# Cross-attention block: copies between the exponentials, Q2 and Q3 apart, and K3 in three fp32r passes

## The diff under test

K3 is now computed in three fp32r passes: ScalarE copies wk3 into a high part between K1's and K2's copies, VectorE subtracts to get the low part after the norm. VectorE makes its half of the affine rows of x right after K0's low part, and the low parts of K1 to K3 afterwards. On TensorE, between Q2 and Q3 now stand the transposes of unit 1, the value products of unit 0 and the scores of unit 2; Q2 and Q3 move to banks 0 and 4. On ScalarE the copies of transposes and inverse sums stand after the first two of a unit's four exponentials. On VectorE `invert_sums` moves between the two pairs of `scores_out`. `spread_inverse` comes ahead of `project_c` in the loop. Each hunk of the diff below is shown; only that of the list of semaphore names is left out, which adds `wk3_split_hi` and `wk3_split_lo`.

```diff
@@ -96,7 +96,9 @@
         probs_t = sb("probs_t", [P, 2, GH, KC, P], fp32)
         inv_wide = sb("inv_wide", [P, 2, GH, HD], fp32)
         att = sb("att", [P, QT, G, P], fp32)
-        h_hi, h_lo = [sb(n, [P, 4, LQ], fp32r) for n in ("h_hi", "h_lo")]
+        h_at = at(4 * LQ * 4)
+        wk3_hi = sb("wk3_hi", [P, KT, P], fp32r, h_at)
+        h_hi, h_lo = [sb(n, [P, 4, LQ], fp32r, o) for n, o in (("h_hi", h_at), ("h_lo", None))]
 
         ident = sb("ident", [P, P], fp32)
         spark = sb("spark", [P, P], bf16)
@@ -136,6 +138,7 @@
         wv_sb, wv_lo = [sb(n, [P, KT, D], t, w_at[2]) for n, t in (("wv_sb", fp32), ("wv_lo", fp32r))]
         wv_hi = sb("wv_hi", [P, KT, D], fp32r, w_at[3])
         wc_sb = sb("wc_sb", [P, KT, D], fp32)
+        wk3_lo = sb("wk3_lo", [P, KT, P], fp32r, w_at[0] + 3 * TILE)
         places = [(at(TILE), at(TILE)) for _ in range(OWN)]
         for here in w_at:
             places += [(here + 2 * n * TILE, here + (2 * n + 1) * TILE) for n in range(2)]
@@ -161,7 +164,7 @@
         PV_BANKS = [PV_BANK] * (UNITS - 1) + [1]
         INV_BANK = [PV_BANK] * (UNITS - 1) + [0]
         K_BANK = (4, 5, 6, 7)
-        Q_BANK = (4, 5, 6, 7)
+        Q_BANK = (4, 5, 0, 4)
         V_BANK = 7
         MASK_BANK = 2
         C_BANK = 7
@@ -421,6 +424,8 @@
             act.wait_ge(s["cols_loaded"], 16)
             k_high(0)
             k_high(1)
+            act.wait_ge(wk_loaded[3], 16)
+            act.activation(wk3_hi[:, :, :], wk_sb[:, 3], ACT.Copy).then_inc(s["wk3_split_hi"], 1)
             k_high(2)
             act.wait_ge(s["x_tr"], 1)
             for k in range(2):
@@ -442,12 +447,17 @@
             exps(1, range(GH))
             copy_probs_t(0, 0)
             copy_inverse(0)
+            copy_inverse(1)
             q_high(2)
+            copy_probs_t(1, 0)
+            exps(2, range(2))
             q_high(3)
-            for u in range(1, UNITS - 1):
-                exps(u + 1, range(GH))
+            exps(2, range(2, GH))
+            for u in range(2, UNITS - 1):
+                exps(u + 1, range(2))
                 copy_probs_t(u, 0)
                 copy_inverse(u)
+                exps(u + 1, range(2, GH))
                 if 2 <= u < 4:
                     tile_high(EARLY + u - 2)
             copy_probs_t(UNITS - 1, 0)
@@ -592,17 +602,19 @@
             for t in range(QT):
                 dve.wait_ge(s["ln1_rstd"], t + 1)
                 normalise(t, "x_normed")
+            dve.wait_ge(s["wk3_split_hi"], 1)
+            dve.tensor_tensor(wk3_lo[:, :, :], wk_sb[:, 3], wk3_hi[:, :, :].bitcast(fp32), ALU.subtract).then_inc(s["wk3_split_lo"], 1)
+            dve.wait_ge(s["mask_loaded"], 16)
+            dve.tensor_copy(mask_line[0:1, :], mask_raw[0:1, :]).then_inc(s["mask_line_made"], 1)
             dve.wait_ge(s["cols_loaded"], 16)
             k_low(0)
-            k_low(1)
-            dve.wait_ge(s["mask_loaded"], 16)
-            dve.tensor_copy(mask_line[0:1, :], mask_raw[0:1, :]).then_inc(s["mask_line_made"], 1)
-            k_low(2)
             dve.wait_ge(s["x_tr"], 2)
             for k in range(2, KT):
                 ins = dve.tensor_scalar(x_aff[:, k, :], psum[:, 1, (k - 2) * LQ:(k - 1) * LQ],
                                         cols[:, LN1W + k:LN1W + k + 1], cols[:, LN1B + k:LN1B + k + 1], ALU.mult, ALU.add)
             ins.then_inc(s["x_aff_dve"], 1)
+            k_low(1)
+            k_low(2)
             k_low(3)
             dve.wait_ge(s["mask_mm"], 1)
             dve.tensor_scalar(mask_row[:, :], psum[:, MASK_BANK, 0:LK], MASKED, -MASKED, ALU.mult, ALU.add).then_inc(s["mask_ready"], 1)
@@ -616,18 +628,26 @@
             invert_sums(1)
             copy_values(1)
             q_low(2)
+            copy_probs_t(1)
+            scores_out(2, range(2))
+            scale_attention(0)
+            scores_out(2, range(2, GH))
             q_low(3)
-            for u in range(1, UNITS - 1):
+            scale_attention(1)
+            invert_sums(2)
+            for u in range(2, UNITS - 1):
                 scores_out(u + 1, range(2))
-                scale_attention(u - 1)
+                if u > 2:
+                    scale_attention(u - 1)
+                    invert_sums(u)
                 scores_out(u + 1, range(2, GH))
                 if u == UNITS - 2:
                     y_stats(0)
                     layer_moments(0, "ln2")
                 copy_probs_t(u)
-                invert_sums(u + 1)
                 if u == UNITS - 3:
                     hidden(0)
+            invert_sums(UNITS - 1)
             norm_y_out(0)
             copy_probs_t(UNITS - 1)
             affine_y(0)
@@ -681,6 +701,12 @@
 
             def project_k(g, ks=range(KT)):
                 out_k = psum[:, K_BANK[g], 0:LK]
+                if g == 3:
+                    pe.wait_ge(s["wk3_split_lo"], 1)
+                    pe.wait_ge(s["ctx_split_lo"], 2)
+                    three_passes(out_k, [(wk3_hi[:, k, :], wk3_lo[:, k, :], ctx_hi[:, k, :], ctx_lo[:, k, :])
+                                         for k in range(KT)]).then_inc(s["k_mm"], 1)
+                    return
                 pe.wait_ge(wk_loaded[g], 16)
                 for k in ks:
                     pe.wait_ge(ctx_loaded[k // 2], 16)
@@ -690,12 +716,12 @@
 
             def project_q(g):
 
-                if g < 3:
+                if g < 2:
                     pe.wait_ge(s["k_split_lo"], g + 1)
+                elif g == 2:
+                    pe.wait_ge(s["scores_taken"], 2 * GH)
                 else:
-                    pe.wait_ge(s["v_copied"], KC)
-                if Q_BANK[g] == PV_BANK:
-                    pe.wait_ge(s["inv_copied"], 1)
+                    pe.wait_ge(s["probs_t_act"], 2)
                 out_q = psum[:, Q_BANK[g], 0:LQ]
                 if g < 2:
                     pe.wait_ge(wq_loaded[g], 16)
@@ -735,6 +761,8 @@
                     pe.wait_ge(s["x_aff_act"], 1)
                     pe.wait_ge(s["x_aff_dve"], 1)
                     pe.wait_ge(s["mask_ready"], 1)
+                if Q_BANK[g] < GH:
+                    pe.wait_ge(s["q_split_lo"], g + 1)
                 need(pe, "scores_taken", u * GH)
                 passes = ((q_hi, k_hi), (q_hi, k_lo), (q_lo, k_hi))
                 for n, (a, b) in enumerate(passes):
@@ -750,7 +778,9 @@
             def spread_inverse(u):
 
                 pe.wait_ge(s["inv_spread"], u + 1)
-                if u < UNITS - 1:
+                if u == 1:
+                    pe.wait_ge(s["inv_copied"], 1)
+                elif u < UNITS - 1:
                     need(pe, "att_made", u)
                 else:
                     pe.wait_ge(s["scores_taken"], UNITS * GH)
@@ -777,11 +807,10 @@
                 t, g = unit(u)
                 if u == 0:
                     pe.wait_ge(s["v_copied"], KC)
-                    pe.wait_ge(s["q_split_lo"], G - 1)
 
                 if u < UNITS - 1:
                     need(pe, "att_made", u)
-                    pe.wait_ge(s["inv_copied"], u + 1)
+                    pe.wait_ge(s["inv_copied"], max(u + 1, 2))
                 else:
                     pe.wait_ge(s["scores_taken"], UNITS * GH)
                 pe.wait_ge(s["probs_t_act"], u + 1)
@@ -797,7 +826,7 @@
 
 
                 if t == 0:
-                    pe.wait_ge(s["q_split_lo"], G)
+                    pe.wait_ge(s["v_copied"], KC)
                 else:
                     pe.wait_ge(s["hidden_made"], 1)
                 pe.wait_ge(s["wc_loaded"], 16)
@@ -901,15 +930,23 @@
             transpose_probs(0)
             spread_inverse(0)
             project_v(1)
+            spread_inverse(1)
             project_q(2)
+            transpose_probs(1)
+            probs_values(0)
+            scores(2)
             project_q(3)
-            for u in range(1, UNITS - 1):
+            probs_values(1)
+            project_c(0, [0])
+            scores(3)
+            transpose_probs(2)
+            spread_inverse(2)
+            for u in range(3, UNITS - 1):
                 scores(u + 1)
                 probs_values(u - 1)
                 transpose_probs(u)
-                if u >= 2:
-                    project_c((u - 2) // G, [(u - 2) % G])
                 spread_inverse(u)
+                project_c((u - 2) // G, [(u - 2) % G])
             project_c(1, [1])
             transpose_probs(UNITS - 1)
             spread_inverse(UNITS - 1)
```

More of the change, by code:

```diff
@@ L171, in build @@
         names = """cols_loaded mask_loaded v_row_loaded rows_loaded out_stored wc_loaded
-            ctx_split_hi ctx_split_lo wv_split_hi wv_split_lo wq_split_hi wq_split_lo x_split_hi x_split_lo ident_zero ident_ready spark_ready consts mask_line_made mask_mm mask_ready
+            ctx_split_hi ctx_split_lo wv_split_hi wv_split_lo wk3_split_hi wk3_split_lo wq_split_hi wq_split_lo x_split_hi x_split_lo ident_zero ident_ready spark_ready consts mask_line_made mask_mm mask_ready
             tile_split_hi tile_low_dve tile_low_pool
```

## What the kernel has to compute

```python
residual = hidden_states                        # per core: x 256x512, context 256x512
x = layer_norm(hidden_states, ln1_w, ln1_b)
q = (x @ q_w + q_b); k = (ctx @ k_w + k_b); v = (ctx @ v_w + v_b)   # 16 heads of 32
scores = einsum('bhqd,bhkd->bhqk', q, k) / sqrt(32), masked
attn = softmax(scores)
out = einsum('bhqk,bhkd->bhqd', attn, v) -> 256x512
hidden = out @ cproj_w + cproj_b + residual
y = layer_norm(hidden, ln2_w, ln2_b)
y = gelu(y @ fc_w + fc_b) @ proj_w + proj_b     # inner width 2048
return hidden + y
```

## Where the time went without the edit

| | |
|---|---|
| median of 3 runs | 108.57 us (108.51 to 108.78) |
| profiled execution | 108.52 us, span 106.7 us on the slowest core |
| PE (TensorE matmul) busy | 99.4 us, 93% |
| DVE (VectorE) busy | 61.5 us, 58% |
| ACT (ScalarE) busy | 67.2 us, 63% |
| POOL (GpSimd) busy | 42.2 us, 40% |
| longest pieces of the chain that ended last | PE 65%, DMA 11% (all of it the load of wq), ACT 9% |

### One profiled run, no edit

One profiled execution on the slowest core, in us unless ns is written; L12 is line 12 of the kernel. 1 busy time (PEld: TensorE's weight loads), 2 busy tenths in 40 slices (PEclk: granted clock), 3 DMA queues, 4 the chain that ended last, 5 costly groups with the idle time before them and its releaser, 6 DMA issues.

```text
span 106.7 us, 2255 instructions; the slowest of 8 cores (105.3 to 106.7 us)
## 1 busy us (share of the span) xinstructions
PE 99.4 (93%) x791; PEld 82.7 (77%) x791; DVE 61.5 (58%) x178; ACT 67.2 (63%) x179; POOL 42.2 (40%) x40
## 2 busy tenths in 40 slices
PE   6997899999997799999999999999999999999970
PEld 6985877768985665666658899899999999999860
DVE  0215874579438887789857788884564444111450
ACT  5220489877338899886796799996666666333300
POOL 3000519995440031300205139999996444100000
PEclk9999999999999999999999999999999999999999
DMA  3989999999999999830000009710000000000023
GB/s 82 169 223 330 284 328 260 270 355 366 355 290 295 277 315 323 271 120 31 0 6 0 3 28 169 260 41 0 0 0 0 9 0 0 0 0 0 0 81 116
DMA packets 7932, 15.10 MB, mean 141 GB/s; under 512 B 1010, under 2 KB 1266, under 8 KB 7794
## 3 DMA queue, kind: packets, MB, share of 16 engines
q1 hardware_dynamic: 7922, 14.97, 46.5%
HBM read 14.44 MB, written 0.52 MB: 140 GB/s over the span
## 4 chain that ended last, share of the span: by engine, by line
PE 65%; DMA 11%; ACT 9%; SPq 8%; issue 2%; DVE 1%; ACTq 0%; DVEq 0%
DMA wq_sb<-wq 11%; PE psum L673 7%; PE psum L672 7%; PE psum L671 7%; PE psum L855 7%; PE psum L856 7%; PE psum L857 6%; ACT probs L351 6%; PE psum L806 5%; PE psum L837 5%; PE psum L771 5%; PE psum L792 3%; SPq L237 2%; PE psum L745 2%; SPq L231 2%
## 5 line engine op out<-in xcount | busy, mean ns | idle before, releaser
L308 POOL TENSOR_TENSOR w_proj_lo<-w_proj_raw,w_proj_hi 128x512 fp32r<-128x512 f32 x15 | 21.6, 1454 | 20.4 <-ACT w_proj_hi L385 20.4
L351 ACT ACTIVATE probs<-probs,negmax 128x256 f32<-128x256 f32 x32 | 15.9, 498 | 4.1 <-DVE negmax L505 4.1
L546 DVE TENSOR_TENSOR h_lo<-psum,h_hi 128x256 fp32r<-128x256 f32 (+1 forms) x19 | 7.3, 382 | 17.5 <-ACT psum L395 17.2
L394 ACT ACTIVATE h_hi<-psum,cols 128x256 fp32r<-128x256 f32 (+1 forms) x19 | 8.5, 446 | 13.9 <-PE psum L673 12.6
L673 PE MATMUL psum<-y_hi,w_fc_lo 128*128 128x256 f32 x52 | 14.7, 283 | 0.0
L672 PE MATMUL psum<-y_lo,w_fc_hi 128*128 128x256 f32 x52 | 14.7, 283 | 0.0
L671 PE MATMUL psum<-y_hi,w_fc_hi 128*128 128x256 f32 x52 | 14.6, 282 | 0.0
L505 DVE CUSTOM_DVE_ANT_0 probs<-psum,mask_row 128x256 f32<-128x256 f32 x32 | 12.0, 418 | 1.6 <-PE psum L745 1.6
L553 DVE TENSOR_TENSOR w_fc_lo<-w_fc_raw,w_fc_hi 128x512 fp32r<-128x512 f32 x12 | 11.6, 967 | 1.8 <-ACT w_fc_hi L385 0.8
L855 PE MATMUL psum<-w_proj_hi,h_hi 128*128 128x512 f32 x30 | 12.1, 403 | 0.0
L856 PE MATMUL psum<-w_proj_lo,h_hi 128*128 128x512 f32 x30 | 11.8, 394 | 0.0
(11 more groups left out here) (101 smaller groups left out, 201.7 us busy)
## 6 DMA issues: line engine op xcount, KB each, us to landing
w_fc_raw<-fc SPq DMA_DIRECT2D x16, 256.0 KB, 12.7
w_proj_raw<-proj SPq DMA_DIRECT2D x16, 256.0 KB, 12.6
wk_sb<-wk SPq DMA_DIRECT2D x4, 256.0 KB, 5.8
wq_sb<-wq SPq DMA_DIRECT2D x4, 256.0 KB, 10.1
wv_sb<-wv SPq DMA_DIRECT2D x4, 256.0 KB, 8.3
wc_sb<-wc SPq DMA_DIRECT2D x1, 1024.0 KB, 14.8
ctx_sb<-ctx_t SPq DMA_DIRECT2D x2, 256.0 KB, 4.1
res<-x SPq DMA_DIRECT2D x2, 256.0 KB, 6.9
```

The lines of the kernel that those rows point to most:

```text
L308: pool.tensor_tensor(lo[:], raw[:], hi[:].bitcast(fp32), ALU.subtract).then_inc(s["tile_low_pool"], 1)
L351: act.activation(probs[:, u % 2, hh, :], probs[:, u % 2, hh, :], ACT.Exp, bias=negmax[:, u % 2, hh:hh + 1], scale=-1.0, accum_out=sums[:, ...
```

## A guess before measuring

TensorE was taken to bound the kernel, busy without a hole from about 56 us, so an earlier end of attention counts. Of 1.64 us of waits 1.35 was counted, K3 0: 108.57 - 1.35 = 107.2 us, range 106.6 to 108.0.

## Timing with the edit

About level: a run takes 0.36% less time than it did.

| | before | after |
|---|---|---|
| median of 20 runs each | 108.54 us | 108.0 us |
| ratio after / before | | 0.9964, 95% interval 0.9947 to 0.998 |
| span of the profiled core | 106.7 us | 106.5 us |
| PE busy | 99.4 us | 100.1 us |

By the ratio the change makes the kernel about 0.4 us faster (0.36% of 108.54), with 0.2 to 0.6 us inside the interval; the two medians lie 0.54 us apart. 1.35 us were forecast.

What follows compares the result with a forecast made beforehand.

Steps and rivals of the forecast that it cites:

- TensorE bounds the end: From about 56 us on, TensorE is busy without a hole to the last product; how early attention ends counts.
- Four waits, 0.39 + 0.84 + 0.22 + 0.19 = 1.64 us: TensorE's attention waits, for maxima (0.39) and the copy of the inverse sums (the rest); 1.3 to 1.4 us counted as won.
- TensorE's work of 3.2 us per unit stays: In the attention part, TensorE's work per unit is about 3.2 us and unchanged, so only the waits can be won.
- VectorE's slack of a few tenths: With the inversion between two pairs of score reductions, VectorE was said to keep only a few tenths of slack per unit.
- The waits for the copy of the inverse sums stem from the start of the loop: Waits were traced to ScalarE idling 0.96 and 0.89 us while TensorE does Q2 and Q3 in one piece.
- The copies and the work between Q2 and Q3 add up: Earlier ScalarE copies and TensorE work between Q2 and Q3 were together to win most of 1.64 us: 1.3 to 1.4.
- K3 in three passes counts 0: K3 on TensorE some 0.3 us shorter than 1.89 us, wk3's split possibly late; neither reaches the end, so 0.
- The late load of wq2, which was to hide all differences: Q1's copy and unit 1's scores stand behind wq2's split; its load lands at 22.34 us whatever the start does.
- The slower way: wk3's split delays affine rows and Q0 about a microsecond, four units wait 0.3 us for score banks: 109.1 us; slower 0.05.

Runs made afterwards that it cites:

- the scores of unit 3 ahead: Changed kernel with the scores of unit 3 put before the first piece of the output projection on TensorE: 107.63 us, ratio 0.9937 to the kernel before.

## Review

### Why the prediction was right in direction and forecast far too much

The forecast was 107.2 us (106.6 to 108.0) and a gain of 1.35 us; measured were 108.0 us in the median against 108.54, a gain of 0.4 us by the ratio 0.9964 and of 0.54 us by the medians. In the stretch from the first transposes of unit 0 to the MLP most cores gained 0.56 us (32.26 to 31.70). The main cause of the small gain: waits taken from TensorE came back as others. A wait of 0.61 us appeared because the scores of unit 4 now follow those of unit 3 too closely, and the loop's unit stayed 3.27 us because TensorE now waits in it for VectorE's spread of the inverse sums, about 0.08 us each time and too briefly for the timeline to print it. The cores on which this spread also collided with GpSimd once, in unit 1, gained 0.3 us or less, and the slowest core is the time.

- **TensorE bounds the end, so an earlier end of the attention is an earlier end of the kernel.** Right. From the first product of the MLP on TensorE shows no wait in either trace, and to the last product it takes 46.5 us on every core of both.
- **Four waits, 0.39 + 0.84 + 0.22 + 0.19 = 1.64 us, go, and most of it is gained.** This step failed, and it is the one that made the forecast miss. All four did go. But the sum took away old waits and looked for no new ones in the new order. Between the scores of units 3 and 4 TensorE now has only one unit's transposes, until 37.2 us, while VectorE takes the four maxima of unit 3 until 37.7 us: 0.61 us of waiting on every core. Before, a value product and a projection stood in between. Of 1.23 us of waits ahead of unit 4, 0.62 us net were won; the stretch up to there shrank by 0.55 us (13.63 to 13.08). With the first piece of the output projection put between the two scores, the 0.61 us vanished and the stretch shrank by another 0.35 us, to 31.35 us; that kernel took 0.9937 of the time of the kernel before (0.991 to 0.9965).
- **TensorE's work of 3.2 us per unit stays, so the waits of 0.22 and 0.19 us in the loop are won too.** This failed. The three units from the scores of unit 4 to those of unit 7 took 9.83 us with the wait of 0.22 us and 9.80 us without it, and the part from there to the MLP 8.81 us with that of 0.19 us and 8.82 us without. The unit was 3.27 us, set by a circle through TensorE and VectorE: scores, two maxima, scaling, reciprocal, spread, then at once the transpose that needs it, 0.05 us behind the spread, and behind it the projection and the next scores. The prediction had named VectorE's slack of a few tenths, and priced it at nothing. Inverting ahead of the scaling did not help: the transpose waits for the scaling too, and three units took 10.31 us.
- **The waits for the copy of the inverse sums stem from the start of the loop, where ScalarE stands idle beside Q2 and Q3.** This failed. ScalarE's idle time there is longer after the change (1.17, 1.53 and 1.30 us against 0.96 and 0.89), and the waits are gone. With the loop reordered and Q2 and Q3 left in one piece the wait of 0.84 us went as well; with the work put between Q2 and Q3 and the copies left behind four exponentials it grew to 1.05 us. So the order inside the loop made it, most likely the place of the copies; the parts of that order were not run singly.
- **The spread of the inverse sums is 0.23 us.** The prediction left this operation out of its sum, and it should have been in it: the trace of before already had one of 1.11 us, in unit 0. Beside GpSimd's addition to the residual it took 0.95 to 1.32 us in unit 1 on three cores, and the change put the transpose of unit 1 right behind it. Cores 3 and 7 lost 0.45 and 0.55 us by it, out of 0.56 us gained elsewhere, core 5 0.19 us. With that transpose behind Q2 all eight cores took 31.67 to 31.71 us, also the one whose spread took 1.07 us. What this is worth in the kernel's time was not shown: 0.995 (0.9922 to 0.9978) against 0.9964 (0.9947 to 0.998).
- **The copies and the work between Q2 and Q3 add up.** They were summed as independent, and they are not. The reordered loop alone made the stretch 0.17 us longer than before (32.44 us) and the kernel 1.0048 of before (1.0001 to 1.0095): in two units the spread ran into a subtraction by GpSimd, and TensorE waited 0.53 and 0.28 us. The work between Q2 and Q3 alone made the stretch 0.3 us longer (32.57 us), with a wait of 1.05 us for the copy of the inverse sums. Together they save 0.56 us, in part by luck: in the changed kernel the same two spreads miss the subtraction by 0.05 to 0.18 us.
- **K3 in three passes counts 0.** The number was right, and by luck, since the reason given does not hold. Alone it measured 0.9998 (0.9978 to 1.0019). It is 0.2 us shorter where 0.3 were expected, and starts later by as much: from the start of x's transposes behind K2 to K3 1.17 us against 0.97 us in the middle of the cores, from K3 to the mask's product 1.62 us against 1.82 us. The late load of wq2, which was to hide all differences, held TensorE up (0.24 to 0.42 us, before the scores of unit 1) on only four of eight cores before and on two after.
- **The slower way: 0.3 us of waiting per unit for score banks, 109.1 us.** It did not come as told: a wait for score banks came once, the 0.61 us, and the split of K3's weights delayed nothing by a microsecond.

### What to carry to other kernels

When work is moved to fill a hole, write down for each product behind it what it still waits for in the new order: a filler taken from between two dependent steps opens a hole of its own there. Test the parts of a reordering also in pairs; here each half alone made the stretch longer, and the whole made it shorter. And judge a change on the slowest core's worst case, where a short copy may meet another engine, by a stretch that is read on every core.

### What the runs showed of the hardware

**A VectorE copy within SBUF waits out a GpSimd operation.** The spread of 128x128 floats takes 0.23 us alone. When GpSimd has an addition or subtraction of 128x512 running, it ended about 0.1 us after that operation. A copy out of PSUM did not: that of the transposes, 128x512, kept its 0.68 us beside such a subtraction (core 3 after the change, copy from 40.53, GpSimd from 40.03 to 41.31). VectorE and GpSimd after the change, core 3; GpSimd's row is two additions of 1.27 us each, so the second ends at 28.39 us and the copy at 28.48 us:

```profile
25.85 2.54 POOL L320 TENSOR_TENSOR res<-res,rows 128x512 f32<-128x512 f32 x2
...
27.26 1.22 DVE L529 COPY inv_wide<-inv_sum 128x128 f32<-128x128 f32 x1
```

This agrees with the Trainium skill, page "SBUF — State Buffer", section "Who interferes with whom": VectorE and GpSimd share a pair of ports, which one of them holds for a whole instruction while the other is fully blocked, and a copy is among the operations of VectorE that can enter a two-port mode and so ask for it.

**The clock can fall after two short waits.** With the work put between Q2 and Q3 but the loop in its old order, TensorE was idle 0.62 us, made one unit's scores, and was idle 1.05 us; on three of eight cores the granted clock then stood at 0.50 (1.2 GHz) for over 3 us, which cost 1.6 us. On the other five, with the same two waits, it stayed at 1.00. In each of the five executions of that kernel two or three cores had a mean clock of 0.980 to 0.984; in 20 executions of the changed kernel, with one wait of 0.62 us there, none was under 0.992. So the longer wait goes with the fall, but does not decide it alone: with the scores of unit 3 ahead, in whose trace neither wait stands, one core was at 0.984 in one of ten executions. A wait of a microsecond on TensorE can cost more than itself. In the Trainium skill, page "TensorE: Matmul & The Clock Gate", section "What's actually happening", the clock has just these two levels and is set by how busy the array has been; the two levels agree with the 0.50 and 1.00 here.
